# Rope's rotated half added by accumulating transfers from GpSimd, with new orders of the compute engines

## What was changed

The sine product is one full-height operation that stays on its own partitions. GpSimd waits for it and issues two transfers from `rb` to the other half of `ra`, which add into what stands there; both count up one semaphore, `turned_in`. VectorE's add of the two buffers is gone, except for the first four ropes of the kernel, which keep the old way (`added_by_dma`). `rope_high` waits for `turned_in`, and so does the next sine product, as `rb` is single. GpSimd's reductions for the tail are moved between these issues.

```diff
@@ -146,7 +146,7 @@
                    cond_done cond_hi cond_split
                    dq_scaled dq_hi w_ready int_ready sc_raw_in sc_step sc_inv sc_ready
                    wo_ready o_raw_in o_step o_ready y_zero tr_done x1_added
-                   u_read rope_sum v_done v_read
+                   u_read turned_in rope_sum v_done v_read
                    scores_done masked rowmaxed exps summed inverted probs
                    tp_done pt_copied pv_done ctx_hi ctx_split wb_read
                    wsess_in masks_made wsess_masked onehot_made bias_done bias_ready c2_in small_split small_hi
@@ -303,6 +303,17 @@
 
         def rope_sum_of(u):
             return ra[:, u % 2, :].rearrange("p (b s) -> p b s", b=CB)
+
+        def added_by_dma(p4, u):
+
+            return p4 != (0, 0) or u == NU - 1
+
+        def wait_sum(engine, p4, u):
+
+            if added_by_dma(p4, u):
+                engine.wait_ge(S["turned_in"], 32 * (upto(p4, NU, u + 1) - (NU - 1)))
+            else:
+                engine.wait_ge(S["rope_sum"], u + 1)
 
         def turn_bank(k):
 
@@ -528,9 +539,31 @@
                 gp.wait_ge(S["cond_done"], KT * (c + 1))
                 gp.wait_ge(S["stat_x"], c + 1)
                 gp.memset(y[:, CT * c:CT * (c + 1), :], 0.0).then_inc(S["y_zero"], 1)
-            over_partitions("stat_wb", 1, T_WB, T_WB + 1, "top_wb")
-            over_partitions("stat_c2", 1, T_A, T_W2 + 1, "top_c2")
-            over_partitions("stat_c2", 1, T_WS, T_BS + 1, "top_c2")
+
+            def add_turned(p4, u):
+
+                half = HD // 2
+                gp.wait_ge(S["u_read"], upto(p4, NU, u + 1))
+                gp.dma_start(ra[0:half, u % 2, :], rb[half:HD, :], accum_op=ALU.add).then_inc(S["turned_in"], 16)
+                gp.dma_start(ra[half:HD, u % 2, :], rb[0:half, :], accum_op=ALU.add).then_inc(S["turned_in"], 16)
+
+            def step(p4, ahead):
+
+                add_turned(p4, NU - 1)
+                for u in range(NU - 1):
+                    add_turned(ahead, u)
+
+            for g in range(NKV):
+                for c in range(NC):
+                    if (g, c) == (0, 2):
+                        over_partitions("stat_wb", 1, T_WB, T_WB + 1, "top_wb")
+                    if (g, c) == (0, 3):
+                        over_partitions("stat_c2", 1, T_A, T_W2 + 1, "top_c2")
+                        over_partitions("stat_c2", 1, T_WS, T_BS + 1, "top_c2")
+                    if (g, c) == (NKV - 1, NC - 1):
+                        add_turned((g, c), NU - 1)
+                    else:
+                        step((g, c), (g, c + 1) if c + 1 < NC else (g + 1, 0))
             gp.wait_ge(S["masks_made"], 1)
             gp.wait_ge(S["wsess_in"], 16 * B)
             gp.tensor_tensor(ws, ws, cm_t.unsqueeze(2).broadcast_to([P, NT, HID]), ALU.mult).then_inc(S["wsess_masked"], 1)
@@ -745,7 +778,14 @@
                 b = rb[:, :].rearrange("p (b s) -> p b s", b=CB)
                 src = unit_bank[u][:, :].rearrange("p (b s) -> p b s", b=CB)
                 last = KT * u + KT - 1
-                need(dve, S["rope_sum"], upto(p4, NU, u))
+                if u:
+                    wait_sum(dve, p4, u - 1)
+                elif p4 != (0, 0):
+                    dve.wait_ge(S["turned_in"], 32 * (upto(p4, NU, 0) - (NU - 1)))
+                if added_by_dma(p4, u):
+                    dve.scalar_tensor_tensor(out=b, in0=src, scalar=ratio[:, last:last + 1], in1=tables(sin_t, CB),
+                                             op0=ALU.mult, op1=ALU.mult).then_inc(S["u_read"], 1)
+                    return
                 dve.scalar_tensor_tensor(out=b[0:half], in0=src[half:HD], scalar=ratio[half:HD, last:last + 1],
                                          in1=sin_t[half:HD, :].unsqueeze(1).broadcast_to([half, CB, SEQ]), op0=ALU.mult, op1=ALU.mult)
                 dve.scalar_tensor_tensor(out=b[half:HD], in0=src[0:half], scalar=ratio[0:half, last:last + 1],
@@ -775,7 +815,7 @@
                                   ALU.mult).then_inc(S["probs"], 1)
 
             def rope_high(p4, u):
-                dve.wait_ge(S["rope_sum"], upto(p4, NU, u + 1))
+                wait_sum(dve, p4, u)
                 need(dve, S["scores_done"], upto(p4, 2, 0))
                 dve.tensor_copy(rope_write(u, 0), rope_sum_of(u)).then_inc(rope_hi[u], 1)
 
```

The orders within a step are new on all three compute engines. VectorE's, as it stands after:

```diff
+                soft_max(p4, 0)
+                if out4:
+                    add_out(out4, 0)
+                rescale(ahead, 2, 2)
+                soft_shift(p4, 0)
+                if out4:
+                    add_out(out4, 1)
+                between("rope", 4)
+                if out4:
+                    between("out", 1)
+                rope_high(p4, 4)
+                rope_split(p4, 4)
+                rope_cos(ahead, 0)
+                rope_sin(ahead, 0)
+                soft_mask(p4, 1)
+                if out4:
+                    add_out(out4, 2)
+                soft_max(p4, 1)
+                rescale(ahead, 3, 0)
+                soft_norm(p4, 0)
+                if out4:
+                    add_out(out4, 3)
+                soft_shift(p4, 1)
+                rope_cos(ahead, 1)
+                rope_sin(ahead, 1)
+                pt_copy(p4, 0)
+                soft_norm(p4, 1)
+                rope_high(ahead, 0)
+                rope_split(ahead, 0)
+                if out4:
+                    add_out(out4, 4)
+                pieces(0)
+                between("rope", 1)
+                if out4:
+                    between("out", 4)
+                pt_copy(p4, 1)
+                rope_cos(ahead, 2)
+                rope_sin(ahead, 2)
+                if out4:
+                    add_out(out4, 5)
+                rope_high(ahead, 1)
+                between("rope", 2)
+                ctx_lo(p4, 0)
+                pieces(1)
+                rope_split(ahead, 1)
+                rope_cos(ahead, 3)
+                rope_sin(ahead, 3)
+                pieces(2)
+                rope_high(ahead, 2)
+                rope_split(ahead, 2)
+                ctx_lo(p4, 1)
+                between("rope", 3)
+                pieces(3)
+                if out4:
+                    add_out(out4, 6)
+                    add_out(out4, 7)
+                rope_split(ahead, 3)
+                between("end", 0)
+
+            def last_step(p4, out4):
+
+                rope_cos(p4, 4)
+                rope_sin(p4, 4)
+                soft_mask(p4, 0)
...
```

In VectorE's order six or more other operations now lie between a sine product and the `rope_high` of the same unit. TensorE's, up to the first quantum of the last unit; the second half of the scores, the turning of the probabilities and the weighing of the values come later in the step than before:

```diff
+                quantum(ahead, 2, 0)
+                quantum(ahead, 0, 0)
+                quantum(ahead, 2, 1)
+                quantum(ahead, 0, 1)
+                quantum(ahead, 0, 2)
+                quantum(ahead, 2, 2)
+                quantum(ahead, 1, 0)
+                quantum(ahead, 0, 3)
+                if out4:
+                    out_quantum(out4, 0, 3)
+                quantum(ahead, 1, 1)
+                quantum(ahead, 0, 4)
+                if out4:
+                    out_quantum(out4, 2, 0)
+                    out_quantum(out4, 1, 3)
+                quantum(ahead, 1, 2)
+                quantum(ahead, 0, 5)
+                quantum(ahead, 2, 3)
+                if out4:
+                    out_quantum(out4, 2, 1)
+                quantum(ahead, 0, 6)
+                if out4:
+                    out_quantum(out4, 3, 0)
+                quantum(ahead, 1, 3)
+                if out4:
+                    out_quantum(out4, 2, 2)
+                quantum(ahead, 0, 7)
+                quantum(ahead, 1, 4)
+                if out4:
+                    out_quantum(out4, 2, 3)
+                quantum(ahead, 3, 0)
+                quantum(ahead, 1, 5)
+                quantum(ahead, 2, 4)
+                if out4:
+                    out_quantum(out4, 3, 2)
+                    out_quantum(out4, 4, 0)
+                quantum(ahead, 1, 6)
+                quantum(ahead, 3, 1)
+                if out4:
+                    out_quantum(out4, 3, 3)
+                    out_quantum(out4, 4, 1)
+                quantum(ahead, 1, 7)
+                if out4:
+                    out_quantum(out4, 5, 0)
+                    out_quantum(out4, 4, 2)
+                quantum(ahead, 3, 2)
+                quantum(ahead, 2, 5)
+                quantum(ahead, 4, 0)
...
```

More of the change, by code:

```diff
@@ L967, in step @@
             def step(p4, ahead, out4, between, pieces):
+                pieces(4)
                 rope_cos(p4, 4)
                 rope_sin(p4, 4)
-                between("rope", 4)
                 soft_mask(p4, 0)
-                rope_add(p4, 4)
                 soft_max(p4, 0)
[L975 to L978, removed]
                 if out4:
                     add_out(out4, 0)
-                    between("out", 0)
@@ L982, in step @@
[L982 to L986, removed]
+                rescale(ahead, 2, 2)
+                soft_shift(p4, 0)
                 if out4:
                     add_out(out4, 1)
+                between("rope", 4)
+                if out4:
```

(191 more changed lines are left out.)

58 lines of the change are left out of this document (removed).

## The program it belongs to

```python
h = einsum("bct,bcd->bdt", x, weights[condition])            # x: 32 x 64 x 1024
q, k, v = dequant_matmul(h, qw_*, scales_*)                   # int weights, a scale for each 128 rows
def rotate_half(x): x1, x2 = split(x, 2, axis=-1); return concatenate([-x2, x1], axis=-1)
q = q * cos + rotate_half(q) * sin                            # the same for k: a "rope"
p = softmax(where(causal, q @ k.T / sqrt(128), min))          # 32 heads, 8 of k and v, 64 positions
x = x + dequant_matmul(p @ v, qw_o, scales_o)
x = x + ffn(cond2(x))                                         # a base matmul, 8 low-rank experts, top 2
```

## Where the time went without the edit

| what | value |
|---|---|
| time, median of 3 | 1817.74 us |
| the profiled execution: its time, and the span of its trace | 1817.38 us, 1815.3 us |
| busy in the whole span: PE, DVE, ACT, POOL | 94%, 85%, 76%, 3% |
| busy from 600 to 800 us: PE, DVE, ACT, POOL | 197.73, 181.26, 178.44, 0.00 us of 200 |
| granted TensorE clock there | 1.00 |
| mean busy share of the 16 DMA engines there | 0.11 |
| start to start of 512-column matmuls at 829 us, where none waits | 0.21 to 0.22 us |
| from 400 to 1300 us: x count and busy of the short matmuls: values L1677; cx L1714; scores L1692; transposes L1704 | x2007, 125.8; x672, 48.8; x1008, 36.2; x168, 25.2 us |

### One profiled run, no edit

The page is one execution under the profiler, slowest core; times in us unless marked ns, Lnnn a source line. Parts: engine busy times, 40 slices in busy tenths (PEclk is TensorE's granted clock), DMA queues, the critical chain, the costliest instruction groups (busy, mean ns, idle before and its releaser), DMA issues. The chain is left out here.

```text
span 1815.3 us, 34787 instructions
## 1 busy us (share of the span) xinstructions
PE 1712.2 (94%) x13270; PEld 927.1 (51%) x13270; DVE 1534.9 (85%) x2590; ACT 1380.7 (76%) x2341; POOL 60.3 (3%) x50
## 2 busy tenths in 40 slices
PE   5789999999999999999999999999999978999989
PEld 4544555555555555555555555555555534555444
DVE  5899999898989898989899898989898888766632
ACT  4658888989888889898888888898888875443410
POOL 0200000000000000000000000000000001111100
PEclk8999999999999999999999999999999999999999
DMA  7430111021103010201021011103013111100001
GB/s 227 138 91 1 48 47 48 1 65 19 48 1 83 1 48 13 71 13 36 24 59 48 1 50 34 48 1 79 5 56 108 48 59 59 70 36 24 36 24 47
DMA packets 118529, 87.02 MB, mean 48 GB/s; under 512 B 11868, under 2 KB 110564, under 8 KB 118372
## 3 DMA queue, kind: packets, MB, share of 16 engines
q1 hardware_dynamic: 117732, 84.73, 15.7%
q10 hardware_dynamic: 640, 0.13, 0.0%
HBM read 76.45 MB, written 8.39 MB: 47 GB/s over the span
## 5 line engine op out<-in xcount | busy, mean ns | idle before, releaser
L1330 ACT ACTIVATE pj<-pj,ratio 128x512 f32<-128x512 f32 x865 | 579.0, 689 | 77.2 <-PE pj L1667 70.8
L1665 PE MATMUL pj<-hid,wts 128*128 128x512 f16 x1024 | 392.8, 384 | 30.0 <-ACT pj L1330 11.0
L1667 PE MATMUL pj<-hid,wts 128*128 128x512 f16 x1024 | 390.7, 382 | 0.0
L1339 ACT ACTIVATE sbk<-sbk,wts 128x512 f32<-128x512 f32 x384 | 263.9, 687 | 27.4 <-PE sbk L1732 22.5
L1339 ACT ACTIVATE sa<-sa,wts 128x512 f32<-128x512 f32 x384 | 263.3, 686 | 8.5 <-PE sa L1732 8.4
L1665 PEld LDWEIGHTS pj<-hid,wts 128*128 128x128 f16 x1024 | 100.0, 98 | 195.4 <-ACT pj L1330 86.1
L1677 PEld LDWEIGHTS tp<-wts,hid 128*128 128x128 f16 x3072 | 181.7, 98 | 31.2 <-DVE wts L569 3.5
L1677 PE MATMUL tp<-wts,hid 128*128 128x128 f16 x3072 | 192.5, 219 | 0.1
L1330 ACT ACTIVATE ex<-ex,ratio 128x512 f32<-128x512 f32 x193 | 130.3, 675 | 12.9 <-PE ex L1667 12.7
L1667 PEld LDWEIGHTS pj<-hid,wts 128*128 128x128 f16 x1024 | 100.8, 98 | 73.9 <-issue 1.4
L739 DVE SCALAR_TENSOR_TENSOR work<-pj,ratio,cos_t 128x512 f32<-128x512 f32 x128 | 95.5, 746 | 32.0 <-PE pj L1667 31.9
(11 more groups left out here) (250 smaller groups left out, 2987.6 us busy)
## 6 DMA issues: line engine op xcount, KB each, us to landing
wts<-qo_d SPq DMA_DIRECT2D x64, 256.0 KB, 3.0
y<-x_d SPq DMA_DIRECT2D x7, 2048.0 KB, 8.3
wts<-qq_d SPq DMA_DIRECT2D x35, 256.0 KB, 3.2
int_even<-qq_d SPq DMA_DIRECT2D x29, 256.0 KB, 3.0
out_d<-y SPq DMA_DIRECT2D x11, 512.0 KB, 2.6
work<-qv_d SPq DMA_DIRECT2D x16, 256.0 KB, 6.9
work<-sv_d SPq DMA_DIRECT2D x16, 256.0 KB, 8.3
hid<-wb_d SPq DMA_DIRECT2D x4, 1024.0 KB, 9.5
```

The source lines that it names most:

```text
L1330: act.activation(unit_bank[u][:, :], unit_bank[u][:, :], ACT.Copy, scale=ratio[:, KT * u + j:KT * u + j + 1]).then_inc(u_scaled[u], 1)
L1339: act.activation(out_bank[t % 2][:, :], out_bank[t % 2][:, :], ACT.Copy, scale=o_ratio[:, REP * t + h:REP * t + h + 1]).then_inc(o_scaled[ ...
L1665: mm(bank[:, :], w_int[:, u, j, :], hid[:, 0, j, CH * c:CH * (c + 1)], start=j == 0, stop=False, skip_group_check=True)
L1667: mm(bank[:, :], w_int[:, u, j, :], hid[:, 1, j, CH * c:CH * (c + 1)], start=False, stop=True, skip_group_check=True).then_inc(u_done[u], 1)
```

## Expected

The prediction took TensorE to bound the attention stage; 31 steps winning 0.7 us each gave 22 us, so 1796 us, with transfer latency mostly hidden. The range was 1768 to 1838 us.

## On the chip

Slower: a run takes 0.67% more time than it did.

The changed kernel took 1831.2 us (median of 8 runs, 1825.67 to 1834.18) against 1817.89 us for the kernel before beside it: ratio 1.0067, 95% interval 1.0051 to 1.0083, so slower. The profiled execution took 1830.5 us with a span of 1828.7 us.

The account below looks back on a forecast made before the run.

Parts of the forecast that it names:

- TensorE bounds the attention stage, and its pure work is 41.2 us of a 42.9 us step: Attention stage: TensorE's matmuls busy over 98%; 41.2 us pure work per 42.9 us step, so at most 1.7 us to win.
- VectorE is relieved of 7.2 us a step: VectorE, per rope: the L784 add and one half-height sine product go, 1.43 us a rope, 7.2 us a step.
- Relief and new orders win under half of the 1.7 us that TensorE idles, 22 us in all: Attention steps: VectorE slack and new orders win 0.7 us a step, 31 steps, 22 us; waits for ScalarE's L1330 stay.
- A pair of transfers lands 4 to 6 us after the sine product, and the orders leave room for that: Rope sums: two 128 KB transfers take 4 to 6 us, mostly fitting behind six to ten VectorE operations, 4 to 7 us.
- The way to the slow side: Shared rope buffer: pair lands after 7 to 8 us, holding VectorE; 1.2 us a step more, about 1855 us; slower 0.28.

## Looking back

### Why the prediction was wrong

The measured time, 1831.2 us, is 0.7% above the kernel before, where 1796 us, 1.2% below it, was forecast; the range of 1768 to 1838 us and a chance of 0.28 for slower had room for it. The main cause is that GpSimd's new transfers and SyncE's weight loads are in flight together around every end of a group. There the rope's sum lands late (the pair in 8.4 to 10.8 us from the first issue, where the median of all pairs is 3.7), and to a smaller part the weights do. Without transfers, everything else kept, the kernel took 1768.6 us; with all transfers but a quarter of the weight loads from the third group on, 1788.8 us; with just the last rope of each group, the one that meets the burst of loads, made without transfers, 1812.6 us, all against 1831.2 us.

- *TensorE bounds the attention stage, and its pure work is 41.2 us of a 42.9 us step.* Right: with the transfers gone, most steps took 41.3 to 41.4 us and TensorE was busy for 200.00 of the 200 us looked at. The 41.2 us themselves do not follow from the rows they were said to come from: 144 x 0.216 = 31.1 us for the long matmuls and 236.0 / 21 = 11.2 us for the busy time of the short ones give 42.3 us, which would leave 0.5 us a step to win. Busy times of neighbouring matmuls overlap, so that sum is too high; where the 41.2 us came from stays open, and the runs bear them out.
- *VectorE is relieved of 7.2 us a step.* Right: in a step without weight loads its busy time fell from 36.43 to 29.35 us in 42 us.
- *Relief and new orders win under half of the 1.7 us that TensorE idles, 22 us in all.* Too small: left to themselves they win nearly all of it, 51 us (1819.6 us for the kernel before beside that run, 1768.6 us without transfers). I took TensorE's waits for ScalarE as something that would stay because ScalarE's work stays, but a wait of the weight load is mostly hidden under the matmul before it. Its total for ScalarE's rescale even grew, from 46.5 to 71.1 us, in a stretch whose steps without loads got shorter.
- *A pair of transfers lands 4 to 6 us after the sine product, and the orders leave room for that.* This is the step that failed, and it failed by pricing every transfer from one median. Away from loads a transfer lands in 2.6 us and the pair's second in 3.1 us, and there the orders do hide it: steps without loads were 41.4 us long with transfers as without. But a transfer was priced from one weight load that lands in 3.0 us, while the same list of DMA issues in the profile of before has v's weights at 6.9 us and their scales at 8.3 us:

```profile
work<-qv_d SPq DMA_DIRECT2D x16, 256.0 KB, 6.9
work<-sv_d SPq DMA_DIRECT2D x16, 256.0 KB, 8.3
```

  Among those loads a transfer took up to 9.7 us. It held the rope of the last unit, whose scores come next on TensorE; these waited eight times, once for each group, for 24.1 us in all.
- *The way to the slow side: a pair lands after 7 to 8 us and the shared buffer holds the next sine product.* A pair did land late, 8.4 to 10.8 us after the first issue, but only around a group's end, and what it held was mostly the high part of the rope, on VectorE and on ScalarE (13.8 and 14.8 us of waits in 900 us, against 5.2 us for the sine product). A smaller part was not foreseen at all: the weights become late for VectorE too. Its conversions of output weights wait 11.7 us in 900 us where they waited for none before; 5.3 us of that are there without any transfer, with the new orders and the lighter VectorE alone. The output adds behind them let TensorE stand.

The two sides, then: relief and new orders win 51 us, and the transfers cost 62.7 us, where the forecast had 22 us and nearly nothing. Both are differences to the same run without transfers, so that they add up to the measured loss is no check of its own. Only part of the 62.7 us is told apart: 18.6 us go with the last ropes' transfers, 42.4 us with three quarters of the weight loads from the third group on, and the two overlap.

The Trainium skill's page "DMA: Bandwidth & Descriptors", section "Issuing engines are not separate DMA queues", says that DMAs started by the scalar, sync or gpsimd engine end up on the same 16 DMA engines and interleave. The traces agree: in the changed kernel the transfers from GpSimd took up to 9.7 us among SyncE's loads and 2.6 us apart from them.

### What to carry to other kernels

Work that goes from a compute engine to the DMA engines isn't free even where its latency is hidden in most steps: look in the profile for the stretches where the DMA engines are already busy, and take the landing time from there, not from a median. If only a few of the transfers meet a burst, those few can stay on the compute engine; one in twenty made the difference between 0.7% slower and 0.35% faster here. A mean busy share (here 11% of the DMA engines from 600 to 800 us before) says nothing of such bursts.

### What the runs showed of the hardware

- After a wait of 3.45 us in the profile of the changed kernel, seven matmuls of 512 columns started 0.41 to 0.43 us apart, not 0.22. The granted clock from 1277.27 to 1281.10 us was 0.56 in the mean, and the doubled distance is that of the lower of TensorE's two clocks (1.2 and 2.4 GHz); so that wait cost some 1.5 us more (7 x 0.21) than its own length. From 120 to 1470 us 54 long matmuls are that slow in the changed kernel, 8 in the kernel before and 10 without transfers, so the half clock makes up an estimated 9 us (44 x 0.21) of the 62.7 us that the transfers cost. It doesn't follow every wait: none was slow after waits of 2.44 and 2.92 us. The timeline of TensorE (start us, us):

```profile
1277.27 1.10 PE L1687 MATMUL tp<-kb,qb 128*128 128x64 f16 x24 [3.45 <-DVE qb L828]
1278.18 0.61 PE L1660 MATMUL pj<-hid,wts 128*128 128x512 f16 x1
1278.59 0.63 PE L1662 MATMUL pj<-hid,wts 128*128 128x512 f16 x1
...
1281.14 0.38 PE L1662 MATMUL pj<-hid,wts 128*128 128x512 f16 x1
1281.36 0.38 PE L1660 MATMUL pj<-hid,wts 128*128 128x512 f16 x1
```

- GpSimd is busy for 0.81 us with the first transfer of a pair and for 1.13 us with the second (medians), which starts 0.52 us after the first. But in every seventh pair, 22 of 156, beginning with the fourth, the second does not start until 0.25 to 0.27 us after the first has landed: 2.8 to 4.9 us after the first's start, and once, at the end of a group, 8.2 us. With the eight last ropes' pairs left out the spacing by count is the same, so it goes by the number of transfers and not by time. The timeline of GpSimd:

```profile
853.40 0.81 POOL L547 DMA_DIRECT2D work<-work  x1 [5.10 <-DVE work L786]
856.25 0.81 POOL L548 DMA_DIRECT2D work<-work  x1 [2.04 <-issue]
```

  What holds the second transfer there, no run tells.
- An adding transfer of 128 KB from 64 partitions to 64 others landed in 2.6 us in the median when no load was in flight. By the Trainium skill's page "DMA: Bandwidth & Descriptors", section "Anatomy of one DMA — SWDGE (gpsimd) path", an estimate from its fit of 2.0 us and bytes / 436e3 is 2.3 us; the trace has 2.6.
